# Rest products of a grouped 3x3 layer: one-block rests with high and low parts stacked in 32-row tiles, and residual inputs in one slot

**Trace summary.** The page is one execution under the profiler, slowest core; times in us unless marked ns, Lnnn a source line. Parts: engine busy times, 40 slices in busy tenths (PEclk is TensorE's granted clock), DMA queues, the critical chain, the costliest instruction groups (busy, mean ns, idle before and its releaser), DMA issues.

```text
span 2926.3 us, 50193 instructions
## 1 busy us (share of the span) xinstructions
PE 2813.2 (96%) x19376; PEld 2230.3 (76%) x19376; DVE 1931.3 (66%) x2696; ACT 1446.7 (49%) x2333; POOL 627.9 (21%) x521
## 2 busy tenths in 40 slices
PE   8999799999899949999999999999999999999999
PEld 7998699998799837777677777767777677776776
DVE  5454643333555567877777777777877777777775
ACT  4443222221666635555555555555555555555554
POOL 0000323231000032223222222322223222232221
PEclk9999899999999979999999999999999999999999
DMA  6543000000354465545455554555545455554552
GB/s 218 196 178 125 33 1 1 1 1 1 140 194 182 182 209 175 177 161 175 160 166 189 167 178 159 172 165 176 183 161 179 160 169 166 163 176 157 166 173 70
DMA packets 250372, 424.70 MB, mean 145 GB/s; under 512 B 17080, under 2 KB 247480, under 8 KB 250040
## 3 DMA queue, kind: packets, MB, share of 16 engines
q1 hardware_dynamic: 250168, 421.93, 43.3%
HBM read 319.09 MB, written 102.78 MB: 144 GB/s over the span
## 4 chain that ended last, share of the span: by engine, by line
PE 61%; ACT 2%; DMA 0%; issue 0%; DVE 0%; POOL 0%; SPq 0%; POOLq 0%
PE d_bank L1043 36%; PE d_bank L1121 12%; PE d_bank L1032 10%; PE d_bank L1056 3%; ACT d_h L900 2%; DMA d_y_win<-y_spill 0%; POOL d_v L863 0%; DVE d_w_lo L968 0%; DVE d_y_win L930 0%; DVE d_v L937 0%; DVE d_w_hi L971 0%; SPq L774 0%; DVE d_res L956 0%; SPq L814 0%; SPq L813 0%
## 5 line engine op out<-in xcount | busy, mean ns | idle before, releaser
L1043 PE MATMUL d_bank<-d_v,d_w_hi 128*128 128x448 f32 x3360 | 989.7, 370 | 0.0
L900 ACT ACTIVATE d_h<-d_bank,par 128x448 f32<-128x448 f32 x896 | 530.2, 633 | 595.7 <-PE d_bank L1043 318.7
L990 DVE TENSOR_SCALAR d_h<-d_bank,par 128x448 f32<-128x448 f32 x896 | 580.7, 679 | 356.4 <-PE d_bank L1043 216.0
L863 POOL CAST d_v<-d_v 64x896 fp32r<-64x896 f32 x448 | 501.6, 1120 | 1347.5 <-ACT d_x_win L884 1305.6
L1043 PEld LDWEIGHTS d_bank<-d_v,d_w_hi 128*128 128x128 f32 x3360 | 631.4, 188 | 89.6 <-issue 34.8
L1043 PE MATMUL d_bank<-d_v,d_w_lo 128*128 128x448 f32 x1680 | 616.3, 367 | 0.0
L1032 PE MATMUL d_bank<-d_v,d_w_hi 32*128 32x448 f32 x3584 | 350.2, 402 | 40.1 <-POOL d_v L863 40.1
L1121 PE MATMUL d_bank<-d_h,d_w_out 128*32 128x448 f32 x3584 | 360.0, 542 | 22.9 <-ACT d_h L900 21.9
L1043 PEld LDWEIGHTS d_bank<-d_v,d_w_lo 128*128 128x128 f32 x1680 | 315.9, 188 | 26.2
L1032 PEld LDWEIGHTS d_bank<-d_v,d_w_hi 32*128 32x128 f32 x3584 | 173.6, 183 | 203.1 <-issue 156.1
L930 DVE SCALAR_TENSOR_TENSOR d_y_win<-d_y_win,coef,d_x_win 128x448 f32<-128x448 f32 x336 | 292.1, 896 | 12.9 <-DMA d_y_win<-y_spill 12.9
(11 more groups left out here) (107 smaller groups left out, 3270.8 us busy)
## 6 DMA issues: line engine op xcount, KB each, us to landing
d_x_win<-x_dram SPq DMA_DIRECT2D x84, 672.0 KB, 5.2
d_y_win<-y_spill SPq DMA_DIRECT2D x84, 672.0 KB, 6.5
y_spill<-c_y SPq DMA_DIRECT2D x28, 1792.0 KB, 6.2
d_x_res<-xr_dram SPq DMA_DIRECT2D x112, 448.0 KB, 6.1
out_dram<-d_res SPq DMA_DIRECT2D x224, 224.0 KB, 2.0
a_x<-x_dram SPq DMA_DIRECT2D x27, 1792.0 KB, 6.9
d_y_res<-y_spill SPq DMA_DIRECT2D x112, 112.0 KB
d_x_win<-x_dram SPq DMA_DIRECT2D x28, 448.0 KB, 3.7
```

What stands on the lines that cost most here:

```text
L863: nc.gpsimd.tensor_copy(two_rows_of_tiles(ring[half], WT, 2, r), two_rows_of_tiles(ring[half], tile, 2, r)).then_inc(mix_done, 1)
L900: nc.scalar.activation(h[:, n % HB, :], hid(pos // OCT, k % OCT), ACT.Relu, bias=pv("hid_b")[:, k:k + 1]).then_inc(h_act, 1)
L990: nc.vector.tensor_scalar(h[:, n % HB, :], hid(pos // OCT, k % OCT), pv("hid_b")[:, k:k + 1], 0.0, ALU.add, ALU.max).then_inc(h_dve, 1)
L1043: ins = nc.tensor.matmul(hid(o, j), w[p % 2][:, o * OCT + j, :], two_rows(side, tile, r + dr, NB + NB * dc), start=o == 1 and n == 0, stop ...
```

**Old kernel.**

- time, median of 3: 2916.8 us (2915.09 to 2921.84)
- time of the profiled execution: 2928.1 us
- its span: 2926.3 us
- mean granted TensorE clock: 0.987
- busy: PE, PEld, DVE, ACT, POOL: 96%, 76%, 66%, 49%, 21%
- rests of stage d (L1032), first and last start: 1061.5 and 2919.3 us: 112 steps of 16.6 us
- 1900 to 2300 us: PE busy, PEclk, DMA share: 395.02 of 400 us, 1.00, 0.53
- PE idle from 1200 us on, by its waits: 21.3 us, 20.5 of them L1121 for ACT L900
- DMA issues, issue to landing (median): out_dram<-d_res 2.0 us, d_x_res<-xr_dram 6.1, d_y_win<-y_spill 6.5

**Task.**

```python
# layer 0: 64 images, 1024 channels, 14 x 14
out = relu(_bn(_conv(x, w1, b1), g1, be1))            # 1x1, 1024 -> 256
out = relu(_bn(_conv(out, w2, b2), g2, be2))          # 3x3, 256 -> 256
out = _bn(_conv(out, w3, b3), g3, be3)                # 1x1, 256 -> 1024
x = relu(x + softplus(residual_scale)[0] * out)
# layer 1: 64 models, each sees 144 = 9 * 16 channels of the perception
# (x and its 8 shifted copies, 9216 channels), has 128 hidden and 16 outputs
perception = _perceive(x).reshape(b, 64, 144, h, w)
hdn = relu(einsum('bmchw,mdc->bmdhw', perception, w1) + b1)
dx = einsum('bmdhw,mcd->bmchw', hdn, w2) + b2
return x + dx.reshape(b, 1024, h, w)
```

**Modification.** The eight models of an octet are put into two sets by the size of their rest: 0, 3, 4, 7 have one block of 16 rows, and 1, 2, 5, 6 have two. For the first set a new ring `stack` holds, in each quarter of 32 rows, the block's high part in 16 rows and its low part in the other 16, and the weights of the block stand twice. Its rests are two matmuls a model (high weights by stack, low weights by stack) and no longer three; the second set keeps three. To fill the ring, in each step 16 transfers of SyncE's queue copy 16 rows of two image rows each from `v_hi` and `v_lo` to the last two slots of `h`, and GpSimd copies those two slots into the ring. The evictions into these two slots, positions 14 and 15 of a step, and the first rests of the next step wait for that copy. `x_res` and `y_res` have one slot in place of two: `x_res` is loaded at the start of its own step, and the window and then `y_res` are issued behind the 16 transfers. The order of the models and their banks follow the sets.

```diff
-ORDER = (0, 2, 4, 6, 1, 3, 5, 7)
-PAIRS_WRAPPED = ((2, 4), (3, 5))
+
+ORDER = (0, 3, 4, 7, 1, 2, 5, 6)
+SETS = (ORDER[:4], ORDER[4:])
+PAIRS_WRAPPED = ((3, 4), (2, 5))
...
-        x_res = sb("d_x_res", [P, 2, 2, COLS], F32)
-        y_res = sb("d_y_res", [P, 2, 2, COLS], F32)
+        x_res = sb("d_x_res", [P, 2, COLS], F32)
+        y_res = sb("d_y_res", [P, 2, COLS], F32)
         v_rows = (WT + 2) * (RING + 1) + 1
         v = sb("d_v", [P, 2, v_rows, ROWP], F32R)
         v_hi, v_lo = v[:, 0, :, :], v[:, 1, :, :]
+        stack_rows = 2 * (RING + 1) + 1
+        stack = sb("d_stack", [P, stack_rows, ROWP], F32R)
+        block_in, stack_done = sem("d_block_in"), sem("d_stack_done")
         h = sb("d_h", [P, HB, COLS], F32)
         h_raw = h[:, :, :].rearrange("p b n -> p (b n)")[:, 0:(WPP + RESTS) * P]\
             .rearrange("p (k m) -> p k m", m=P)
         res = sb("d_res", [P, 2, COLS], F32)
+
+        blocks = h[:, HB - 2:HB, :]
...
-        def hid(o, j):
-
-            return banks[(j % 2 == o) * 4 + j // 2][:, 0:COLS]
+        def hid(j):
+
+            return banks[(j in SETS[1]) * 4 + j // 2][:, 0:COLS]
...
+            def stack_blocks(u):
+
+                r, step = place(u)[1], u - 2
+                sync.wait_ge(lo_done, 3 * u + 3)
+                if u >= 1:
+                    sync.wait_ge(stack_done, u)
+                if step >= 1:
+                    sync.wait_ge(second_done, PHASES * step)
+                for q, j in enumerate(SETS[0]):
+                    block = (j + group_blocks(j)[1][0]) % OCT
+                    src = slice(block * GC, block * GC + GC)
+                    for ring, to in ((v_hi, block), (v_lo, block ^ 1)):
+                        for o in range(2):
+                            sync.dma_start(as_rows(blocks[to * GC:to * GC + GC, o, :]),
+                                           two_rows(ring[src], o + (q + 1) % 2, r, NB).bitcast(F32))\
+                                .then_inc(block_in, 16)
...
             def load_x_res(step):
                 p, _, col = place(step)
-                if step >= 2:
-                    sync.wait_ge(comb_done, 2 * (step - 2) + 2)
-                sync.dma_start(x_res[:, step % 2, :, :], xr_t[:, 2 * p:2 * p + 2, col:col + COLS])\
+                if step >= 1:
+                    sync.wait_ge(comb_done, 2 * step)
+                sync.dma_start(x_res[:, :, :], xr_t[:, 2 * p:2 * p + 2, col:col + COLS])\
                     .then_inc(x_res_in[step % 2], 16)
 
             def load_y_res(step):
                 p, _, col = place(step)
-                if step >= 2:
-                    sync.wait_ge(res_relu, 2 * (step - 2) + 2)
+                if step >= 1:
+                    sync.wait_ge(res_relu, 2 * step)
                 for o in range(2):
                     for first, count, pattern in diagonal(y3, 2 * p + o, COLS, col):
-                        sync.dma_start(y_res[first:first + count, step % 2, o, :], pattern)\
+                        sync.dma_start(y_res[first:first + count, o, :], pattern)\
                             .then_inc(y_res_in[step % 2], 16)
...
+            stack_blocks(0)
             load_window(2)
+            stack_blocks(1)
...
                     store(step - 1, 0)
                     store(step - 1, 1)
+                    load_x_res(step)
+                if step + 2 < STEPS:
+                    stack_blocks(step + 2)
+                if step + 4 < STEPS:
+                    load_window(step + 4)
                 if step + 1 < STEPS:
                     load_y_res(step + 1)
-                    load_x_res(step + 1)
-                if step + 4 < STEPS:
-                    load_window(step + 4)
...
             for u in range(STEPS):
                 pool.wait_ge(hi_done, 3 * u + 3)
+                if u >= 1:
+                    pool.wait_ge(stack_done, u)
                 mix(v_hi, u, 4 * u)
                 pool.wait_ge(lo_done, 3 * u + 3)
                 mix(v_lo, u, 4 * u + 2)
+                pool.wait_ge(mix_done, 4 * u + 4)
+                pool.wait_ge(block_in, 256 * (u + 1))
+                nc.gpsimd.tensor_copy(two_rows_of_tiles(stack, 0, 2, place(u)[1]), as_rows_of_tiles(blocks))\
+                    .then_inc(stack_done, 1)
...
+                if pos >= HB - 2:
+                    act.wait_ge(stack_done, min(step + 3, STEPS))
                 k = group_at(step, pos)
...
-            def rest_products(step, o, odd):
+            def rest_products(step, o, two):
 
                 p, r, _ = place(step)
-                for n, (w, side) in enumerate(((w_hi, v_hi), (w_lo, v_hi), (w_hi, v_lo))):
-                    for q in range(4):
-                        j, tile = 2 * q + odd, o + (q + 1) % 2
+                steps = ((w_hi, v_hi), (w_lo, v_hi), (w_hi, v_lo)) if two else ((w_hi, stack), (w_lo, stack))
+                for n, (w, side) in enumerate(steps):
+                    for q, j in enumerate(SETS[two]):
+                        tile = o + (q + 1) % 2
                         dr, dc = SHIFTS[shift_of(p * WPP + o * OCT + j, 2 * p + tile == KT)]
                         rows = slice(q * QUARTER, (q + 1) * QUARTER)
-                        ins = nc.tensor.matmul(hid(o, j), w[p % 2][rows, WPP + 2 * o + odd, :],
-                                               two_rows(side[rows], tile, r + dr, NB + NB * dc),
-                                               start=o == 0 and n == 0, stop=o == 1 and n == 2)
-                        if o == 1 and n == 2:
+                        ins = nc.tensor.matmul(hid(j), w[p % 2][rows, WPP + 2 * o + two, :],
+                                               two_rows(side[rows], tile if two else o, r + dr, NB + NB * dc),
+                                               start=o == 0 and n == 0, stop=o == 1 and n == len(steps) - 1)
+                        if o == 1 and n == len(steps) - 1:
                             ins.then_inc(first_done, 1)
...
-                pos = ORDER.index(j ^ 1)
+                pos = ORDER.index(j)
...
-                rest_products(step, 0, 0)
+                rest_products(step, 0, 1)
                 if step >= 1:
                     pe.wait_ge(comb_done, 2 * step)
-                rest_products(step, 0, 1)
+                pe.wait_ge(stack_done, min(step + 2, STEPS))
+                rest_products(step, 0, 0)
 
             def second_rests(step):
-                for odd in range(2):
+                for two in range(2):
                     if 2 * (step // CHUNKS) + 1 == KT - 1:
-                        pe.wait_ge(half_done, 8 * (step % CHUNKS) + 6 + 2 * odd)
-                    rest_products(step, 1, odd)
+                        pe.wait_ge(half_done, 8 * (step % CHUNKS) + 6 + 2 * two)
+                    rest_products(step, 1, two)
...
-        index = p * RESTS + 2 * o + j % 2
+        index = p * RESTS + 2 * o + (j in SETS[1])
         main_blocks, rest_blocks = group_blocks(j)
         for to, which in ((main[k], main_blocks), (rest[index], rest_blocks)):
             for n in which:
                 row = (j + n) % OCT * GC
                 to[row:row + GC] = blocks[n]
+        if len(rest_blocks) == 1:
+            row = ((j + rest_blocks[0]) % OCT ^ 1) * GC
+            rest[index, row:row + GC] = blocks[rest_blocks[0]]
```

More of the change, by code:

```diff
@@ L57 @@
 HB = 16
+PHASES = 2
 RING = 7
@@ L739, in group_at, with as_rows_of_tiles @@
             return step // CHUNKS * WPP + pos // OCT * OCT + ORDER[pos % OCT]
-        def hid(o, j):
-            return banks[(j % 2 == o) * 4 + j // 2][:, 0:COLS]
+        def hid(j):
+            return banks[(j in SETS[1]) * 4 + j // 2][:, 0:COLS]
         def acc(o):
             return banks[o]
+        def as_rows_of_tiles(a):
+            return a.rearrange("p t (r n) -> p t r n", r=2)
         def as_rows(a):
@@ L851, in _ @@
         def _(pool):
-            for ring in (v_hi, v_lo):
-                nc.gpsimd.memset(ring[:, 0:v_rows:RING + 1, NB:NB + ROW].bitcast(F32), 0.0).then_inc(zeros_done, 1)
+            for ring, rows in ((v_hi, v_rows), (v_lo, v_rows), (stack, stack_rows)):
+                nc.gpsimd.memset(ring[:, 0:rows:RING + 1, NB:NB + ROW].bitcast(F32), 0.0).then_inc(zeros_done, 1)
                 nc.gpsimd.memset(ring[:, :, 0:NB].bitcast(F32), 0.0).then_inc(zeros_done, 1)
@@ L864, in mix @@
                                           two_rows_of_tiles(ring[half], tile, 2, r)).then_inc(mix_done, 1)
-            pool.wait_ge(zeros_done, 6)
+            pool.wait_ge(zeros_done, 9)
             for u in range(STEPS):
                 pool.wait_ge(hi_done, 3 * u + 3)
+                if u >= 1:
+                    pool.wait_ge(stack_done, u)
                 mix(v_hi, u, 4 * u)
@@ L888, in residual_relu @@
                 act.wait_ge(res_sum, 2 * step + o + 1)
-                nc.scalar.activation(x_res[:, step % 2, o, :], y_res[:, step % 2, o, :], ACT.Relu,
+                nc.scalar.activation(x_res[:, o, :], y_res[:, o, :], ACT.Relu,
```

(26 more changed lines are left out.)

**After the run.** Run time went up by 28.0%.

The change made the kernel slower: 3735.0 us (median; 3732.4 to 3739.4) against 2918.6 us (median of four; the three of the table before give 2916.8), a ratio of 1.280 with a 95% interval of 1.278 to 1.282. That is 816 us, or 7.3 us in each of the 112 steps of the last stage.

A forecast was written before the change was run, and what follows sets the result against it. TensorE bounds the last stage (395 of 400 us busy); its 46 us saving alone gives about 2871 us, but a new 17.2 us loop against 16.6 us steps costs 75 us overall: 2990 us predicted, range 2870 to 3090.

The forecast's parts named there:

- The direction: Whole kernel: slower, at 2990 us; chances 0.67 slower, 0.05 same, 0.28 faster.
- the loop: Chain around each last-stage step through transfers, copy and last evictions: 17.2 us against 16.6, or 75 us in all.
- the gain on TensorE: Last stage: 46 us saved in 112 steps, not showing behind the longer loop; alone it would give about 2871 us.
- The wait that it forecast at the rests behind the second phase: Last stage: PE should wait at the second phase and also at the rests behind it; no separate size given.
- The term of the issues: SyncE's queue, each step: 15 issues ahead of the last transfer, at 0.38 us an issue.
- The other parts of the fill: After the issues: landing 2.0 us, GpSimd copy 1.2 us with its hand-overs, 3.3 us together, in a 9.0 us fill.
- the loop forecast: Each last-stage step: 8.25 us kept from the old step plus a 9.0 us fill, 17.2 us against 16.6.
- The saving: TensorE's rests: two sets of four overlapped matmuls fewer a step, 0.20 us a set, 0.41 us a step.
- The forecast of a harmless `x_res` load: Load about 6.1 us ahead of its use before; may delay DVE by half a microsecond that PE doesn't need.

**Why the prediction was wrong.**

**Main cause.** The change puts 16 small transfers a step in a row on one queue, and each takes it 0.63 us, with two image rows or with one. These 10.3 to 11.3 us of issues lie in a loop that runs once a step: last low part, 16 issues, landing, GpSimd's copy, last evictions, second phase, first rests, mains, next low part. That loop takes 23.8 us where a step took 16.6, and TensorE stands still for 5.3 us of it on average (597 us in 112 steps). With eight of the same transfers the kernel took 2933.4 us, with none 2895.2 us, with all sixteen at half the size 3668.7 us, and with the full change 3735.0 us.

**The direction and the loop were right.** The prediction named this loop, and that the gain on TensorE would not show. The trace after shows it: 597 us of idle time before the second phase, released by evictions that waited for the ring's copy. The wait that it forecast at the rests behind the second phase did not come: there is one of 6.9 us, at the start of the stage. In every later step the rests follow a second phase that has waited for the same copy already.

**The term of the issues was mis-sized: 0.38 us forecast, 0.63 measured.** It was set between a store of 128 rows (0.357 us) and the quickest load of `y_res` (0.422 us), both in the trace of the kernel before. The same row gave 0.749 us as the median load of `y_res`, a transfer like the new ones in that it covers some of the partitions and is issued in a row with others. Fifteen issues at 0.63 in place of 0.38 us make 3.8 us a step. In a usual step it was 12.9 us from the last low part to the last evictions against a forecast of 9.0; where one issue took 1.66 us it was 13.9. The other parts of the fill held: 2.0 us to the landing, 0.94 us for the copy against 1.2. The 0.749 us would have given a fill of 14.5 us and a step of 22.8 us, near the measured 23.8, but by luck in part: an issue would have been too dear by 0.11 us, and the clock would still have been left out.

**The clock was left out of the sum: about 2.4 us a step.** After 5.1 us without a matmul (6.1 in a step with one slow issue) the granted clock stood at 0.50, the 1.2 GHz level. With eight transfers, where the clock stayed at 1.00, it took 7.73 us from the restart in the second phase to the end of the next last low part (2.37 to the first main, 5.36 from there). With the full change it took 10.17 us in the usual step (3.81 and 6.36) and 9.46 in the one with the slow issue (3.82 and 5.64). The difference, 2.44 and 1.73 us, would be about 270 and 190 us in 112 steps. The Trainium skill, page "TensorE: Matmul & The Clock Gate", Part 1, says that an idle TensorE drops to half rate; this trace agrees, with 0.50 granted after the wait. So a forecast wait has to be priced with the matmuls behind it, at the lower level. The two errors together, 3.9 us in the fill and 2.4 us of clock, are 6.3 of the 6.6 us between the loop forecast (17.2) and the measured one (23.8).

**The range ended at 3090 us because the doubt about one issue was held small and the clock had no term.** The loss grows by 112 times each microsecond that the loop is longer than a step, so the doubt about one issue's time counts 15 times 112. From 0.38 to 0.75 us, the span that the rows allowed, that is over 600 us; the range gave it 100. By the prediction's own sum an issue of 0.46 us already cost about 210 us, which is 3127 us and outside its range.

**The saving was sized right.** With the transfers left out a step took 16.12 us against 16.54: 0.42 us, against 0.41 forecast for two sets of four overlapped matmuls. From the first second phase to the last it took 43.5 us less (1088.0 to 2889.7 against 1077.4 to 2922.6 us). The span of that kernel's profiled execution is 32.8 us shorter (2893.5 against 2926.3 us) and its median 21.6 us (2895.2 against 2916.8): the second phase of the first step began 10.6 us later, behind the fills that are made before the stage starts. The 11 us between the two comparisons are those by which the profiled execution of the kernel before (2928.1 us) lay above its median.

**The forecast of a harmless `x_res` load held in the full change, where the long step hid it.** VectorE's idle time for it was 11.3 us in the whole kernel, and with no transfers it was none. With eight transfers, at a step of 16.6 us, it was 207.3 us, and with all sixteen written straight into the ring, at 20.0 us, 429.3 us: the load stands behind the issues of the transfers, of the window, of `y_res` and of the stores, and one slot leaves it no step of lead. So what the single slot costs depends on what is issued ahead of its load and on how long the step is. The queue's time is paid by all that is issued behind it. The Trainium skill, page "DMA: Bandwidth & Descriptors", section "Issuing engines are not separate DMA queues", calls the sequencer's time to start a transfer usually small beside the transfer. Here the measurement differs: 0.59 us of issue to 2.0 us from issue to landing, and since landings overlap and issues on one queue do not, 16 of them cost 10 to 11 us of issues and one landing of 2 us.

**What to carry to other kernels.**

Small transfers on one queue are priced by their number times the time of one issue, with a range from the cheapest to the dearest issue of a similar shape in the trace, and that product is set against the slack of the loop that it joins, not against the load on the DMA engines (a mean share of 0.45 in the last stage here). Where the new loop is longer than the step, take the excess times the number of steps, and add what the low clock costs after each wait. A range must carry the doubt of one issue multiplied in the same way.

**What the runs showed of the hardware.**

- A transfer of 16 rows within the chip's memory takes the queue 0.593 us (median) with two pieces of 896 bytes a row and 0.589 us with one, where a store of 128 rows of 1792 bytes took 0.357 us: neither bytes nor pieces set the time. What does was not found.
- One and the same load can take the queue longer behind such transfers: the load of `x_win` took 0.39 us (median) in the kernel before and without transfers, and 0.58 us right behind 16 or 8 of them.
- GpSimd's copy of 128 rows of 896 took 0.94 us (median) in the full change, when VectorE was mostly idle beside it, and also with eight transfers, where it ran beside VectorE's evictions. With the transfers left out it ran beside VectorE's window sums and took 1.21 us, and these sums took 1.35 us (median), where those of the kernel before took 0.68. So it matters which operation of VectorE runs beside the copy, not only whether one does.
